# Setup makes only the modulation rows that are read; gates bounded in later stages; first attention loads ahead of the zero fill; SiLU ahead of the routing exponent

**Profile.** The page is one execution under the profiler, slowest core; times in us unless marked ns, Lnnn a source line. Parts: engine busy times, 40 slices in busy tenths (PEclk is TensorE's granted clock), DMA queues, the critical chain, the costliest instruction groups (busy, mean ns, idle before and its releaser), DMA issues. The chain is left out here.

```text
span 1717.7 us, 35960 instructions
## 1 busy us (share of the span) xinstructions
PE 1464.0 (85%) x13008; PEld 881.4 (51%) x13008; DVE 1118.3 (65%) x2638; ACT 696.8 (41%) x942; POOL 437.3 (25%) x733
## 2 busy tenths in 40 slices
PE   4787799999999888579999989999977874597797
PEld 3444466665666544224434334343326772597697
DVE  3898355555555579578778777877818755455467
ACT  2221222222222145556656646656653432524314
POOL 1444100000000144422222222132223441707402
PEclk8899799999999899859999999999988986799899
DMA  3200000000000034431121121110013216311203
GB/s 110 58 1 1 1 1 0 0 0 0 0 0 0 21 107 151 137 60 27 20 40 20 21 35 26 20 29 12 2 34 114 88 42 164 68 50 52 51 4 52
DMA packets 91968, 69.47 MB, mean 40 GB/s; under 512 B 50080, under 2 KB 72480, under 8 KB 91552
## 3 DMA queue, kind: packets, MB, share of 16 engines
q1 hardware_dynamic: 91808, 67.34, 15.7%
HBM read 43.79 MB, written 23.13 MB: 39 GB/s over the span
## 5 line engine op out<-in xcount | busy, mean ns | idle before, releaser
L1265 DVE TENSOR_REDUCE MP<-PS 128x1 f32<-128x512 f32 (+3 forms) x768 | 383.7, 551 | 117.4 <-PE PS L1407 77.3
L1383 ACT ACTIVATE PT<-PS 128x1024 f32<-128x1024 f32 (+3 forms) x384 | 290.8, 811 | 166.5 <-PE PS L1453 165.8
L1403 PE MATMUL PS<-KS,QS 96*128 96x512 bf16 (+3 forms) x768 | 242.6, 350 | 27.5 <-DMA KS<-qk_parts 21.8
L1453 PE MATMUL PS<-QS,KS 99*128 99x512 bf16 (+3 forms) x768 | 193.2, 336 | 13.3 <-issue 6.8
L1348 POOL TENSOR_SCALAR_AFFINE_SELECT PT<-PT 128x256 f32<-128x256 f32 x256 | 102.5, 409 | 374.1 <-ACT PT L1383 372.5
L682 DVE TENSOR_TENSOR HH<-PS,SG 128x1024 f32<-128x1024 f32 x72 | 88.2, 1225 | 146.5 <-PE PS L776 135.6
L730 ACT ACTIVATE SG<-PS 128x1024 f32<-128x1024 f32 x72 | 73.0, 1023 | 254.7 <-PE PS L770 254.7
L1403 PEld LDWEIGHTS PS<-KS,QS 96*128 96x128 bf16 x768 | 71.6, 99 | 203.9 <-DVE MP L1265 109.8
L1430 PE MATMUL PS<-PT,VG 128*32 128x512 f32 (+3 forms) x1536 | 166.4, 506 | 5.7 <-POOL PT L1348 5.6
L759 PEld LDWEIGHTS PS<-WD,HH 128*128 128x128 f32 x1152 | 138.7, 192 | 30.6 <-issue 30.6
L776 PE MATMUL PS<-HT,WU 128*128 128x512 f32 x288 | 137.2, 599 | 10.8 <-DVE HH L682 10.8
(11 more groups left out here) (293 smaller groups left out, 2427.0 us busy)
## 6 DMA issues: line engine op xcount, KB each, us to landing
future_v<-VF SPq DMA_DIRECT2D x8, 1024.0 KB, 4.3
VF<-future_v SPq DMA_DIRECT2D x8, 1024.0 KB, 5.3
qk_parts<-PARTS SPq DMA_DIRECT2D x24, 256.0 KB, 2.6
QS<-qk_parts SPq DMA_DIRECT2D x96, 64.0 KB
KS<-qk_parts SPq DMA_DIRECT2D x96, 64.0 KB
XR<-ht_mid SPq DMA_DIRECT2D x8, 512.0 KB, 19.0
h<-H SPq DMA_DIRECT2D x8, 256.0 KB, 2.3
H<-h SPq DMA_DIRECT2D x8, 256.0 KB, 2.9
```

Of the source, the lines that this page charges most:

```text
L1265: nc.vector.reduce_max(c.MP[:, t, half, h:h + 1], c.PS[:, max_bank(u), 0:w], X_AXIS).then_inc(max_taken, 1)
L1383: nc.scalar.activation(c.PT[:, u % 2, p, :, 0:w], c.PS[:, 2 * p:2 * p + 2, 0:w], ACT.Exp).then_inc(exp_done, 1)
L1403: last = nc.tensor.matmul(c.PS[:, bank, 0:w], c.QS[0:KM, slot, h, t * P:(t + 1) * P], c.KS[0:KM, slot, h, 512 * half:512 * half + w], star ...
L1453: mm = nc.tensor.matmul(c.PS[:, h, 0:w], c.KS[0:KA, g, h, s * P:(s + 1) * P], c.QS[0:KA, g, h, first:first + w], start=True, stop=True)
```

**Starting point.**

| what | us |
|---|---|
| median of 3 runs | 1714.48 |
| lowest, highest | 1709.16, 1715.92 |
| the profiled execution's own time | 1719.38 |
| its span | 1717.7 |

**Task.**

```python
mod = (silu(c) @ wmod).reshape(4, 6, 1, 128)     # per layer
sa, ca, ga, sb, cb, gb = mod[:, 0], ..., mod[:, 5]
ga = (2 * (ga >= 0) - 1) * maximum(abs(ga), 0.25)   # the bounded gates
gb = (2 * (gb >= 0) - 1) * maximum(abs(gb), 0.25)
x = x + ga * attn(layernorm(x) * (1 + ca) + sa)
x = x + gb * ffn(layernorm(x) * (1 + cb) + sb)
# layer 0: attn = causal linear attention with a 4-wide elu+1 feature map, 16 heads
#          ffn  = softmax router, top 2 of 8 experts (silu(x wg) * (x wu)) wd, and one shared
#                 expert under a sigmoid gate
# layer 1: attn = causal softmax attention, 16 heads of 8, with 4 "future" keys for each token
#          ffn  = two layers of a top-2-of-64 mixture of Kronecker products
```

**Change tried.** Setup makes only the columns and rows that are read: 6 column products in place of 24; of layer 0 the two gate rows, of layer 1 the first three rows and the last gate. It bounds only layer 0's first gate. Layer 0's second gate and a "+ 1" of layer 1 go to the end of linear attention, layer 1's two gates into the last chunk of the experts. X is loaded right behind the conditions, and the small weights are loaded from ScalarE's queue. In the experts stage the routing exponent moves from ahead of the first SiLU to behind it, and its use from expert 0 to expert 1. In attention the first eight loads are issued ahead of the zero fill; VectorE zeroes QS of all groups, and ScalarE no longer does.

```diff
--- before.py
+++ after.py
@@ -81,6 +81,18 @@
 def bcast(ap, shape):
     return ap.broadcast_to(shape)
 
+def bound_gate(nc, dve, fix, k, g, sign, size):
+
+    nc.vector.tensor_scalar(sign, g, 0.0, 2.0, ALU.is_ge, ALU.mult).then_inc(fix, 1)
+    nc.vector.tensor_scalar(size, g, -1.0, None, ALU.mult).then_inc(fix, 1)
+    dve.wait_ge(fix, k + 2)
+    nc.vector.tensor_scalar_add(sign, sign, -1.0).then_inc(fix, 1)
+    nc.vector.tensor_tensor(size, size, g, ALU.max).then_inc(fix, 1)
+    dve.wait_ge(fix, k + 4)
+    nc.vector.scalar_tensor_tensor(g, size, 0.25, sign, ALU.max, ALU.mult).then_inc(fix, 1)
+    dve.wait_ge(fix, k + 5)
 
 
 def setup(nc, m, c, dram):
@@ -96,7 +108,6 @@
         (c.BQKV[:, 64:128], dram["L0_attn_bk"].partition_broadcast(P)),
         (c.BQKV[:, 128:256], dram["L0_attn_bv"].partition_broadcast(P)),
         (c.BO[:, :], dram["L0_attn_bo"].partition_broadcast(P)),
-        (c.X[:, :, :], dram["L0_attn_x"].rearrange("b (n p) d -> p (b n) d", p=P)),
     ]
     cond = [
         (c.COND[:, 0, :], dram["L0_c"]),
@@ -104,15 +115,16 @@
         (c.WMOD[:, 0, :], dram["L0_wmod"]), (c.WMOD[:, 1, :], dram["L1_wmod"]),
     ]
     ROWS = [(l, b) for l in range(2) for b in range(B)]
+    COLS0 = (SHIFT_A, SCALE_A, SHIFT_B, SCALE_B)
     with nc.Block() as block:
 
         @block.sync
         def _(sp):
             for dst, src in cond:
                 sp.dma_start(dst, src).then_inc(cond_loaded, 16)
-            for dst, src in loads:
-                sp.dma_start(dst, src).then_inc(loaded, 16)
-            sp.wait_ge(loaded, 16 * len(loads))
+            sp.dma_start(c.X[:, :, :], dram["L0_attn_x"].rearrange("b (n p) d -> p (b n) d", p=P)
+                         ).then_inc(loaded, 16)
+            sp.wait_ge(loaded, 16 * (len(loads) + 1))
 
         @block.gpsimd
         def _(pool):
@@ -141,17 +153,19 @@
 
         @block.scalar
         def _(act):
+            for dst, src in loads:
+                act.dma_start(dst, src).then_inc(loaded, 16)
             act.wait_ge(cond_loaded, 16 * len(cond))
             nc.scalar.activation(c.COND[:, :, :], c.COND[:, :, :], ACT.Silu).then_inc(silu_done, 1)
 
-            for n, (l, b) in enumerate(ROWS):
+            for n, j in enumerate((GATE_A, GATE_B)):
                 act.wait_ge(rows_mm, n + 1)
-                k = 2 * (n % 2)
-                nc.scalar.copy(c.MROW[:, l, b, 0:4, :],
-                               c.PS[:, k, :].rearrange("p (j d) -> p j d", d=D))
-                nc.scalar.copy(c.MROW[:, l, b, 4:6, :],
-                               c.PS[:, k + 1, 0:256].rearrange("p (j d) -> p j d", d=D)
+                nc.scalar.copy(c.MROW[:, 0, :, j, :], c.PS[:, n, :].rearrange("p (b d) -> p b d", d=D)
                                ).then_inc(rows_out, 1)
+            for b, bank in enumerate((2, 3, 5, 6)):
+                act.wait_ge(rows_mm, b + 3)
+                nc.scalar.copy(c.MROW[:, 1, b, 0:3, :], c.PS[:, bank, 0:384].rearrange("p (j d) -> p j d", d=D))
+                nc.scalar.copy(c.MROW[:, 1, b, GATE_B, :], c.PS[:, bank, 384:512])
 
         @block.vector
         def _(dve):
@@ -160,47 +174,32 @@
                 nc.vector.tensor_copy(c.CB[:, n, :], bcast(c.COND[:, l, b:b + 1], [P, P])
                                       ).then_inc(bc_done, 1)
             dve.wait_ge(cols_mm, 1)
-            nc.vector.tensor_copy(c.MCOL[:, :, :, :], c.PS[:, 4, 0:48].rearrange(
-                "p (l j b) -> p l j b", l=2, j=6)).then_inc(cols_out, 1)
+            nc.vector.tensor_copy(c.MCOL[:, 0, 0:2, :], c.PS[:, 4, 0:8].rearrange("p (j b) -> p j b", b=B))
+            nc.vector.tensor_copy(c.MCOL[:, :, 3:5, :], c.PS[:, 4, 8:24].rearrange("p (l j b) -> p l j b", l=2, j=2)
+                                  ).then_inc(cols_out, 1)
             dve.wait_ge(cols_out, 1)
-            for j in (SCALE_A, SCALE_B):
-                nc.vector.tensor_scalar_add(c.MCOL[:, :, j, :], c.MCOL[:, :, j, :], 1.0)
-            dve.wait_ge(rows_out, len(ROWS))
-            for j in (SCALE_A, SCALE_B):
-                nc.vector.tensor_scalar_add(c.MROW[:, :, :, j, :], c.MROW[:, :, :, j, :], 1.0)
-
-            k = 0
-            for j in (GATE_A, GATE_B):
-                g = c.MROW[:, :, :, j, :].rearrange("p l b d -> p (l b) d")
-                nc.vector.tensor_scalar(c.CB[:, :, :], g, 0.0, 2.0, ALU.is_ge, ALU.mult).then_inc(fix, 1)
-                nc.vector.tensor_scalar(c.CB2[:, :, :], g, -1.0, None, ALU.mult).then_inc(fix, 1)
-                dve.wait_ge(fix, k + 2)
-                nc.vector.tensor_scalar_add(c.CB[:, :, :], c.CB[:, :, :], -1.0).then_inc(fix, 1)
-                nc.vector.tensor_tensor(c.CB2[:, :, :], c.CB2[:, :, :], g, ALU.max).then_inc(fix, 1)
-                dve.wait_ge(fix, k + 4)
-                nc.vector.scalar_tensor_tensor(g, c.CB2[:, :, :], 0.25, c.CB[:, :, :], ALU.max,
-                                               ALU.mult).then_inc(fix, 1)
-                dve.wait_ge(fix, k + 5)
-                k += 5
-
-            nc.vector.tensor_copy(c.GATE[:, :, :], c.MROW[:, 1, :, GATE_B, :])
+            nc.vector.tensor_scalar_add(c.MCOL[:, 0, SCALE_A, :], c.MCOL[:, 0, SCALE_A, :], 1.0)
+            nc.vector.tensor_scalar_add(c.MCOL[:, :, SCALE_B, :], c.MCOL[:, :, SCALE_B, :], 1.0)
+            dve.wait_ge(rows_out, 1)
+            bound_gate(nc, dve, fix, 0, c.MROW[:, 0, :, GATE_A, :], c.CB2[:, 0:4, :], c.CB2[:, 4:8, :])
 
         @block.tensor
         def _(pe):
             pe.wait_ge(silu_done, 1)
-            for l in range(2):
-                for j in range(6):
-                    o = (l * 6 + j) * B
-                    last = nc.tensor.matmul(c.PS[:, 4, o:o + B], c.WMOD[:, l, j * D:(j + 1) * D],
-                                            c.COND[:, l, :], start=True, stop=True)
+            for n, (l, j) in enumerate([(0, j) for j in COLS0] + [(1, SHIFT_B), (1, SCALE_B)]):
+                last = nc.tensor.matmul(c.PS[:, 4, n * B:(n + 1) * B], c.WMOD[:, l, j * D:(j + 1) * D],
+                                        c.COND[:, l, :], start=True, stop=True)
             last.then_inc(cols_mm, 1)
-            for n, (l, b) in enumerate(ROWS):
-                pe.wait_ge(bc_done, n + 1)
-                if n >= 2:
-                    pe.wait_ge(rows_out, n - 1)
-                k = 2 * (n % 2)
-                nc.tensor.matmul(c.PS[:, k, :], c.CB[:, n, :], c.WMOD[:, l, 0:512], start=True, stop=True)
-                nc.tensor.matmul(c.PS[:, k + 1, 0:256], c.CB[:, n, :], c.WMOD[:, l, 512:768],
+            pe.wait_ge(bc_done, B)
+            for n, j in enumerate((GATE_A, GATE_B)):
+                for b in range(B):
+                    last = nc.tensor.matmul(c.PS[:, n, b * P:(b + 1) * P], c.CB[:, b, :],
+                                            c.WMOD[:, 0, j * D:(j + 1) * D], start=True, stop=True)
+                last.then_inc(rows_mm, 1)
+            pe.wait_ge(bc_done, 2 * B)
+            for b, bank in enumerate((2, 3, 5, 6)):
+                nc.tensor.matmul(c.PS[:, bank, 0:384], c.CB[:, B + b, :], c.WMOD[:, 1, 0:384], start=True, stop=True)
+                nc.tensor.matmul(c.PS[:, bank, 384:512], c.CB[:, B + b, :], c.WMOD[:, 1, GATE_B * D:(GATE_B + 1) * D],
                                  start=True, stop=True).then_inc(rows_mm, 1)
 
 
@@ -283,7 +282,7 @@
     H, F, G = 16, 4, 8
     names = ("stats", "moments", "var_eps", "rstd", "normed", "turned", "h_ready", "qkv_mm", "qkv_out", "exp", "phi",
              "kv_dve", "kv_pool", "cum_mm", "low_mm", "k_sum", "prod", "red", "den", "rec", "o", "o_turned", "o_out",
-             "proj", "y", "gated", "res")
+             "proj", "y", "gated", "res", "gate_b")
     s = {n: m.sem("la_" + n) for n in names}
     X4 = c.X[:, :, :].rearrange("p (b n) d -> p b n d", b=B)
     nth = lambda i, h: 2 * i + h + 1
@@ -426,6 +425,8 @@
                 if i + 2 < NC:
                     stats(i + 2)
                 projected(i, 1)
+            bound_gate(nc, dve, s["gate_b"], 0, c.MROW[:, 0, :, GATE_B, :], c.CB2[:, 0:4, :], c.CB2[:, 4:8, :])
+            nc.vector.tensor_scalar_add(c.MROW[:, 1, :, SCALE_A, :], c.MROW[:, 1, :, SCALE_A, :], 1.0)
 
         @block.gpsimd
         def _(pool):
@@ -594,7 +595,7 @@
     hot, sum_done, rec_done, cw_done = (m.sem("ex_" + n) for n in ("hot", "sum", "rec", "cw"))
     gate_mm, up_mm, silu_done, mul_done, down_mm, acc_done = (
         m.sem("ex_" + n) for n in ("gate_mm", "up_mm", "silu", "mul", "down_mm", "acc"))
-    y_done, res_done = m.sem("ex_y"), m.sem("ex_res")
+    y_done, res_done, gates = m.sem("ex_y"), m.sem("ex_res"), m.sem("ex_gates")
     X4 = c.X[:, :, :].rearrange("p (b n) d -> p b n d", b=B)
     HT = c.HT[:, :, :].rearrange("p b t -> p (b t)")
     loaded, loads = c.experts_loaded, load_experts(nc, m, c, dram)
@@ -681,7 +682,7 @@
                     dve.wait_ge(up_mm, done(i, NE, e))
                     nc.vector.tensor_tensor(c.HH[:, e % 2, :, :], c.PS[:, 4:6, :], c.SG[:, e % 2, :, :],
```

(51 more changed lines are left out.)

**After the run.** The kernel now needs 1.6% less time.

The kernel after takes 1689.5 us (median of 4 executions, 1686.09 to 1694.1) against 1715.2 us of the kernel before (4 executions, 1709.16 to 1720.26): a ratio of 0.9844, 95% interval 0.982 to 0.9869. That is about 27 us less; the forecast was 28.5 less. The profiled execution took 1686.09 us with a span of 1684.2, the shortest of its four, while the one profiled before (1719.38) was among the longest of its kernel, so the 33.5 us between the two spans are more than the change is worth.

What follows compares the result with a forecast made beforehand. Three places (setup, experts, attention) were each taken as bound by a chain, not by an engine's total load; 17 - 1 + 10 + 2.5 = 28.5 us less gives 1686 us, range 1678 to 1695.

Steps and rivals of the forecast that it cites:

- Setup, 17 us: Setup: VectorE's end work holds the stage until 36.21 us; with less work it ends near 19, 17 us less.
- a quarter of the column products left, 1.3 us of 5.29: Setup: only six of 24 column products are left, about 1.3 of 5.29 us.
- the 18: Setup: estimate that the last row is copied near 18 us.
- X was taken to have landed in time: Setup: X has landed by the time the last row is copied, near 18 us.
- The moved gate, 1 us back: End of linear attention: five half-size bounding operations cost about 2.3 us, partly hidden behind GpSimd's last residual; 1 us back.
- The two bounds in the last chunk of the experts: Last chunk of the experts: the two gate bounds moved there fit VectorE's waits.
- The experts, 10.8 us counted as 10: Experts: with SiLU first, TensorE's 1.54 us wait goes in seven of eight chunks, 10.8 us, of which 10 counted.
- Attention, 2.5 us: Start of attention: two thirds of the loads start at once, the rest behind three memsets; first matmul earlier, 2.5 us.
- the forecast had 11: Start of attention: VectorE's longer zero fill ends near 733 us.
- The strongest way to the other side: Whole kernel: table loads on the path (20 us), moved gates 8 us exposed, setup held by X saves only 15; 1728 us.

Runs made afterwards that it cites:

- the setup part alone: Kernel after with the exponent back ahead of the first SiLU and attention as before; new setup and moved gate bounds stay: 1699.84 us, ratio 0.9907.
- the SiLU part alone: Kernel before with only the exponent moved behind the first SiLU and the weights computed in expert 1: 1700.91 us, ratio 0.9912.

**Why the prediction was right, and which of its terms were off.**

The kernel became 25.7 us faster by the medians (1715.2 to 1689.5), about 27 by the ratio of 0.9844. The main causes are two: setup ends 17.4 us earlier (linear attention starts at 18.8 us instead of 36.2), and in the experts stage TensorE no longer waits for a SiLU that stood behind the exponent (the stage takes 403.3 us instead of 415.7). With the setup part alone the kernel took 1699.84 us, with the SiLU part alone 1700.91, against 1715.54.

**Setup, 17 us: right in size, 17.4.** It was said that VectorE's end work held the stage, that half of the row products go and one gate of half the size is left. The traces show three pieces. The last row is copied at 18.0 us instead of 24.9, 6.9 us: the row products start 2.2 us earlier, and from there to the last copy it takes 8.5 us and not 13.2. One term in it was wrong. The forecast had a quarter of the column products left, 1.3 us of 5.29; half of them are (6 of 12, each of which stands as two rows in the profile), and they took 2.73 us. That the last row came at 18.0 as forecast in spite of those 1.4 us is in part luck, as the 18 was an estimate that was not added up from terms. With all four gates bounded in setup again, linear attention started at 24.7 us: VectorE's work behind the last row is then 5.9 us and no longer 10.5, 4.6 us, since layer 0's gates are bounded while layer 1's rows are still made. Moving the other bounds out of setup gives the last 5.9. X was taken to have landed in time; with X loaded last, linear attention started at 19.55 us in one execution, so its place ahead of the small weights is worth about 0.75 us.

**The moved gate, 1 us back: too small, 2.1.** The forecast took five operations at about 2.3 us and more than half of them hidden behind GpSimd's residual. The chain became 4.47 us with its "+ 1", from 154.91 to 159.38, and ended 1.75 us behind GpSimd. The same operations took 0.42, 0.43 and 0.69 us in setup, where GpSimd was idle, and 0.95, 0.83 and 1.21 us here, where GpSimd was at its residual; GpSimd's own went from 0.72 to as much as 0.90. The Trainium skill says in "SBUF — State Buffer", "Who interferes with whom", that the ports which VectorE and GpSimd share are an exclusive lock: where both need them, the one that issues first has them for its whole instruction, and the other waits. These rows agree in that the operations of both engines took longer where they overlap; no run here isolates the lock. The price was taken from a stretch in which the other engine was idle, and that is the step that failed. From VectorE's last addition of the output bias to the experts it took 7.43 to 7.44 us in all five kernels with the moved gate, and 5.35 in the two with the old setup (5.0 with all gates in setup again); the whole stage took 143.2 us after, 141.4 before and 141.1 with all gates in setup again, but its length also varies by 2 us between executions of the same code. What deferral nets in the traces is 3.2 us up to the end of the experts, and the timed medians of the two kernels (1688.68 and 1689.5) don't resolve it. The two bounds in the last chunk of the experts did fit VectorE's waits: the chunk took 48.20 us with and without them.

**The experts, 10.8 us counted as 10: mechanism right, the size per chunk small.** It was said that seven of the eight chunks lose a wait of 1.54 us. With the setup part alone, so with the old order, the stage took 414.8 us, and 403.3 with the new one: 11.5 us, 1.64 in each of seven chunks. In the second chunk, from the logits' matmuls to expert 1's up matmuls 7.74 us passed before (237.21 to 244.95) and 6.10 after (220.46 to 226.56), 1.64 us less, where the row showed a wait of 1.54:

```profile
237.21 0.96 PE L749 MATMUL PS<-WR,HT 128*128 128x9 f32 x8
```

The wait in the row understates the loss by 0.1 us: without it the up matmuls start 0.11 us before the end that the profile gives to the matmuls ahead of them. That, and the rounding from 10.8 down to 10, is the term that was mis-sized. The first chunk got 1.1 us faster too, but not by the order: its four up matmuls of expert 0 took 3.04 us in the kernel before and 2.00 with the setup part alone and the old order, a matter of when TensorE's granted clock rose from half (1.2 GHz) to full (2.4 GHz). Two thoughts about what else could carry the gain are ruled out: one more table load per chunk costs nothing, as the first one runs while TensorE makes the logits and the others while it does expert 1's matmuls; and putting the weights back into expert 0 left the stage at 403.4 us. The Trainium skill gives 1283 ns for such a load ("ScalarE: Activation LUTs", "What ACT_TABLE_LOAD costs"), and the rows here agree with 1.28 us; it adds about 1380 ns of drain to every switch, 2.66 us in all, and that the rows do not show: SiLU ended at 224.30, and the exponent began at 225.61, 1.31 us later. The measurement decides, so a switch is counted here at 1.3 us.

**Attention, 2.5 us: right in size on average (2.2), by a chain that was only half seen.** It was said that loads ahead of the zero fill bring the first matmul forward. In the two traces of before and after they bring the first maximum forward by 0.2 us only, 13.5 to 13.3 us behind the stage's first fill. Two things held it. VectorE now zeroes six tiles one after another, each 1.76 us with about 0.4 us between, and so can take its first maximum only at 707.3, 13.3 us in, where the forecast had 11, which is the six fills without the pauses between them. And the last four loads are issued at 700.68, behind three of those fills, and land 5.5 us later. But the old stage is not always so quick: over four executions it took 13.5, 17.0, 14.9 and 16.7 us, because its twelve loads took from 9 to 13 us, while the new one took 13.3 in all four. The mean gain is 2.2 us, so that the forecast's 2.5 came out near is in part luck: the forecast did not have the spread of the old loads, and had VectorE's fills 2 us too short. With the old attention stage the kernel took 1692.32 us, 2.8 us over the kernel after, with intervals of the ratios that overlap (0.9838 to 0.988, and 0.982 to 0.9869).

**The sum.** The stages give 17.4 - 1.8 + 12.4 + 2.2 = 30.2 us, of which 0.9 in the experts is not the order's; the ratio gives 27, with an interval of 22 to 31. The two main parts alone gave 15.7 and 14.6 us, together 30.3. The rest of the kernel is the same code, and its stages differ from one execution to the next by more than that gap: the query and key stage takes 125.4 to 128.8 us, attention from the first maximum 557.0 to 563.4, and the rest of layer 1 414.1 to 419.3. That is how the two profiled spans come to differ by 33.5 us: 5.8 of them lie in attention behind the first maximum. The forecast of 28.5 us came this near with two errors that partly cancel: the gate's cost was 1 us too low, and the experts' gain 1.5 us too low. The strongest way to the other side, table loads and gates on the path and setup held by X, did not come about in any of its three parts.

**What to carry to other kernels.**

Look at the end of a stage that every engine waits for: work there that only a later stage reads costs its full length, and much of it can overlap or go, but price it where it lands, since three of the VectorE operations took about twice as long beside GpSimd. Moving work out of setup netted 3 to 4 us in the traces here, which the timed runs did not resolve; the larger part of setup's gain was work that went or overlapped. On an engine that serves both a hot chain and a side job with another function table, put the hot one first, even at the price of one more table load, if the loads fall where the engine waits anyway. And measure the start of a DMA-bound stage in several executions before saying what a change of it is worth.

**What the runs showed that was not expected.**

- The same twelve loads of 64 KB, issued at the same distance behind the stage's start, were all there 9.3, 12.8, 10.6 and 12.5 us after the first issue in four executions. With eight of them started earlier, VectorE's fills and no longer the loads set the first maximum, 13.3 us behind the fill in all four executions of the new stage.
- VectorE's fills of 32, 64 and 128 partitions took 1.76 us each: here a fill of fewer partitions was no shorter, and three partial fills cost as much as three whole ones, with a further 0.4 to 0.5 us between two of them.
- The bounding operations on 512 elements that were placed into the last chunk of the experts took the same as in setup (0.42 to 0.69 us), with GpSimd idle; at the end of linear attention, beside GpSimd's residual, three of them took 0.95, 0.83 and 1.21 us.
